# Fetching eight fields by byte offset, and later splits of two tables, in a recommendation kernel

## What was changed

One quad of tile 1, where there were two, is transposed before the first dots. The two late splits are done in halves, later: the first table's two halves after quad 3 of the first odd period, the second's in the even period after it. SyncE fetches one field in eight tiles, where there were seven. The ids of these fields have a buffer of their own on partition 0; VectorE multiplies all of them in place by 1024 (the bytes of a row), and SyncE loads 32 at a time and uses them as byte offsets into the table seen as bytes.

```diff
-FETCHED = (3, 5, 7, 9, 11, 13, 15)
-IDS_AT_ONCE = 8
+FETCHED = (3, 5, 6, 8, 10, 12, 14, 15)
+IDS_AT_ONCE = 32
-AHEAD_FIRST = 2
+AHEAD_FIRST = 1
...
-        onehot_at = -(-nc.sbuf_base // 32) * 32
-        fetch_ids = nc.alloc_sbuf_tensor_at("fetch_ids", [P, len(FETCHED), P], i32, offset=onehot_at
-                                            )[select_rows:select_rows + 1]
+        fetch_ids = sbuf("fetch_ids", [1, len(FETCHED), P], i32)
...
-            sp.wait_ge(fetch_ids_loaded, len(FETCHED) * DMA)
+            sp.wait_ge(fetch_bytes_ready, 1)
             for n, t in enumerate(FETCHED):
-                table = tables[fetched_field(t)]
+                table = tables[fetched_field(t)].rearrange("v w -> (v w)").bitcast(u8)
...
-                    for at, row in enumerate(own):
+                    for at, byte in enumerate(own):
                         s = first + at
-                        sp.dma_start(fetched[s:s + 1, n % 2, :], table[bass.ds(row, 1), :]
+                        sp.dma_start(fetched[s:s + 1, n % 2, :].bitcast(u8), table[bass.ds(byte, row_bytes)].unsqueeze(0)
                                      ).then_inc(fetched_loaded[n % 2], DMA)
...
-            def split_table(at):
+            def split_late(at, half):
 
                 n = (at + GATHERED[0]) % n_sel
-                dve.wait_ge(tables_high, (at + 1) * 2)
-                nc.vector.tensor_tensor(sel_low[:, n].rearrange("p c w -> p (c w)"), sel_raw[:, n, :],
-                                        sel_high[:, n].rearrange("p c w -> p (c w)").bitcast(f32), ALU.subtract
-                                        ).then_inc(tables_split, 1)
+                own = slice(half * half_pieces * piece_cols, (half + 1) * half_pieces * piece_cols)
+                dve.wait_ge(tables_high, at * 2 + half + 1)
+                nc.vector.tensor_tensor(sel_low[:, n].rearrange("p c w -> p (c w)")[:, own], sel_raw[:, n, own],
+                                        sel_high[:, n].rearrange("p c w -> p (c w)")[:, own].bitcast(f32),
+                                        ALU.subtract).then_inc(tables_split, 1)
+
+            def fetch_bytes():
+
+                assert max(tables[fetched_field(t)].shape[0] for t in FETCHED) * row_bytes <= 1 << 24
+                dve.wait_ge(fetch_ids_loaded, len(FETCHED) * DMA)
+                words = fetch_ids.rearrange("p n s -> p (n s)")
+                nc.vector.tensor_scalar(words, words, float(row_bytes), None, ALU.mult).then_inc(fetch_bytes_ready, 1)
...
                 emb(0)
-                if t == 1:
-                    split_table(head_tables)
                 build_onehot(early[1], 0)
                 build_onehot(early[1], 1)
                 emb(1)
-                if t == 1:
-                    split_table(head_tables + 1)
                 dots_copy(dve, 0, copy, t - 1, 1)
                 emb(2)
                 turn_dots(t - 1)
                 turn_copy(dve, 0, copy, t - 1)
                 emb(3)
+                if t == 1:
+                    for half in range(2):
+                        split_late(head_tables, half)
                 layer1_copy(dve, 0, bias_relu, t - 1)
...
                 build_onehot(after[0], 0)
+                if t == 2:
+                    split_late(head_tables + 1, 0)
                 layer1_copy(dve, 0, bias_relu, t - 1)
                 build_onehot(after[0], 1)
                 emb(3)
                 layer2_copy(dve, 0, bias_relu, t - 1)
+                if t == 2:
+                    split_late(head_tables + 1, 1)
+                build_onehot(after[1], 0)
                 y_copy(t - 1)
-                build_onehot(after[1], 0)
                 build_onehot(after[1], 1)
...
             for g in range(quads + 1, quads + AHEAD_FIRST):
                 emb_copy(dve, 0, copy, g)
+            fetch_bytes()
             dve.wait_ge(weights_loaded, 5 * DMA)
```

More of the change, by code:

```diff
@@ L52, in build @@
     f32, i32, u32, f32r = mybir.dt.float32, mybir.dt.int32, mybir.dt.uint32, mybir.dt.float32r
+    u8 = mybir.dt.uint8
     ALU, ACT = mybir.AluOpType, mybir.ActivationFunctionType
@@ L56, in build @@
     width = tables[0].shape[1]
+    row_bytes = width * 4
     ctx_width = dense_ctx.shape[1]
@@ L225, in ids_of @@
             return first_ids[:, i - GATHERED[0], :] if p == 0 else sel_ids[job_number(p, i) % 2][:]
-        onehot_at = -(-nc.sbuf_base // 32) * 32
         onehot = sbuf("onehot", [select_rows, SELECT_CHUNKS, pair_cols], f32r)
-        fetch_ids = nc.alloc_sbuf_tensor_at("fetch_ids", [P, len(FETCHED), P], i32, offset=onehot_at
-                                            )[select_rows:select_rows + 1]
-        assert len(FETCHED) * P <= SELECT_CHUNKS * pair_cols and select_rows < P
+        fetch_ids = sbuf("fetch_ids", [1, len(FETCHED), P], i32)
         row_numbers = sbuf("row_numbers", [select_rows, SELECT_CHUNKS])
@@ L255, in build @@
         fetch_ids_loaded = sem("fetch_ids_loaded")
+        fetch_bytes_ready = sem("fetch_bytes_ready")
         tables_loaded = [sem(f"tables_loaded{n}") for n in range(n_sel)]
@@ L338, in _ @@
                         fetch_ids[:, n, first:first + IDS_AT_ONCE], engines=[mybir.EngineType.SP], min_val=0,
-                        max_val=table.shape[0] - 1, skip_runtime_bounds_check_because="ids are rows of their table")
-                    for at, row in enumerate(own):
+                        max_val=(tables[fetched_field(t)].shape[0] - 1) * row_bytes, skip_runtime_bounds_check_because="ids are rows of their table")
+                    for at, byte in enumerate(own):
                         s = first + at
-                        sp.dma_start(fetched[s:s + 1, n % 2, :], table[bass.ds(row, 1), :]
+                        sp.dma_start(fetched[s:s + 1, n % 2, :].bitcast(u8), table[bass.ds(byte, row_bytes)].unsqueeze(0)
                                      ).then_inc(fetched_loaded[n % 2], DMA)
@@ L467, in select @@
                     pe.wait_ge(tables_high, (table_place(i) + 1) * 2)
-                    pe.wait_ge(tables_split, table_place(i) - head_tables + 1)
+                    pe.wait_ge(tables_split, (table_place(i) - head_tables + 1) * 2)
                 if half == 0:
@@ L917, in odd_period @@
                 emb(1)
-                if t == 1:
-                    high_table(head_tables + 1)
                 dots_copy(act, 1, copy, t - 1, 1)
@@ L928, in odd_period @@
                 emb(3)
+                if t == 1:
+                    high_table(head_tables + 1)
                 layer1_copy(act, 1, bias_relu, t - 1)
```

## The computation

```python
e = jnp.stack([tbl_0[ids[:, 0]], ..., tbl_31[ids[:, 31]]], axis=1)   # 2048 x 32 x 256
dots = jnp.einsum('bnd,bmd->bnm', e, e)[:, iu, ju]                   # i < j: 496 pairs
h = jnp.concatenate([dots, dense_ctx], axis=1)                       # 512
h = jnp.maximum(h @ W_top1 + b_top1, 0.0)                            # 512
h = jnp.maximum(h @ W_top2 + b_top2, 0.0)                            # 256
y = h @ W_top3
```

## The kernel as it stood

| what | value |
| --- | --- |
| time, median of 3 | 565.15 us (563.94 to 566.41) |
| profiled execution: its own time / its span | 564.15 us / 562.4 us |
| PE (TensorE) busy | 517.5 us (92%) |
| POOL (GpSimd) busy | 403.4 us (72%), 415 gathers, idle 123.8 us at "issue" |
| DVE (VectorE) busy | 373.7 us (66%) |
| ACT (ScalarE) busy | 282.1 us (50%) |
| SPq (SyncE's queue) fetches of single rows | 896, 64.3 to 535.3 us |
| PE busy in 200 to 300, 300 to 400, 400 to 500 us | 97.18, 98.71, 99.29 us |
| gathers issued in the same stretches | 80, 79, 79 |

### One profiled run, no edit

One profiled execution on the slowest core, in us unless ns is written; L12 is line 12 of the kernel. 1 busy time (PEld: TensorE's weight loads), 2 busy tenths in 40 slices (PEclk: granted clock), 3 DMA queues, 4 the chain that ended last, 5 costly groups with the idle time before them and its releaser, 6 DMA issues.

```text
span 562.4 us, 19477 instructions
## 1 busy us (share of the span) xinstructions
PE 517.5 (92%) x7276; PEld 496.6 (88%) x7276; DVE 373.7 (66%) x808; ACT 282.1 (50%) x425; POOL 403.4 (72%) x421
## 2 busy tenths in 40 slices
PE   0587979999999999999899999999999999999787
PEld 0486979999999999989899999999999999999776
DVE  1397567767776766857676767756776776765542
ACT  0596635634664365635564364634555446635441
POOL 6777877777777777777777777777777777777600
PEclk9999989999999999999999999999999999999888
DMA  8999544444434444443434444435534434343300
GB/s 175 263 254 296 127 116 111 119 121 115 128 112 117 133 118 117 115 125 109 124 112 115 131 119 122 119 110 130 126 108 118 124 116 124 109 124 110 104 3 1
DMA packets 37908, 70.62 MB, mean 126 GB/s; under 512 B 13831, under 2 KB 21022, under 8 KB 37814
## 3 DMA queue, kind: packets, MB, share of 16 engines
q0 software_dynamic: 19920, 54.42, 34.3%
q1 hardware_dynamic: 12250, 9.83, 7.2%
q10 hardware_dynamic: 5644, 5.12, 3.9%
HBM read 69.33 MB, written 0.01 MB: 123 GB/s over the span
## 4 chain that ended last, share of the span: by engine, by line
PE 42%; POOL 22%; SPq 19%; issue 11%; DVE 3%; DMA 3%; ACT 0%; DVEq 0%
POOL rows L365 22%; PE sel_ps L476 15%; PE gram_ps L412 8%; PE tr_ps L379 8%; SPq L342 7%; PE gram_ps L434 4%; SPq L308 3%; PE gram_ps L444 3%; SPq L337 2%; SPq L325 2%; DMA rows<-in_tbl,ids_sb 2%; SPq L307 1%; SPq L323 1%; PE sel_ps L412 1%; PE tr_ps L434 1%
## 5 line engine op out<-in xcount | busy, mean ns | idle before, releaser
L365 POOL DMA_INDIRECT rows<-in_tbl,ids_sb x415 | 402.7, 970 | 127.8 <-issue 123.8
L476 PE MATMUL sel_ps<-onehot,sel_high 125*128 125x256 f32 x720 | 182.0, 292 | 0.1
L476 PE MATMUL sel_ps<-onehot,sel_low 125*128 125x256 f32 x720 | 176.5, 284 | 0.0
L599 ACT COPY emb_t<-tr_ps 128x512 f32<-128x512 f32 (+2 forms) x112 | 122.8, 1100 | 90.3 <-PE tr_ps L379 87.8
L379 PE MATMUL tr_ps<-ident,rows 128*128 128x128 f32 x830 | 116.3, 282 | 30.4 <-DMA rows<-in_tbl,ids_sb 30.1
L599 DVE COPY emb_t<-tr_ps 128x512 f32<-128x512 f32 (+2 forms) x112 | 120.0, 1076 | 34.1 <-PE tr_ps L379 31.6
L476 PEld LDWEIGHTS sel_ps<-onehot,sel_high 125*128 125x128 f32 x720 | 138.9, 193 | 2.8 <-issue 1.8
L476 PEld LDWEIGHTS sel_ps<-onehot,sel_low 125*128 125x128 f32 x720 | 139.0, 193 | 0.0
L379 PEld LDWEIGHTS tr_ps<-ident,rows 128*128 128x128 f32 x830 | 95.4, 144 | 36.4 <-DMA rows<-in_tbl,ids_sb 17.4
L704 DVE TENSOR_SCALAR onehot<-sel_ids,row_numbers 125x256 fp32r<-125x256 int32 x328 | 100.6, 369 | 36.1 <-PE sel_ps L476 21.3
L412 PEld LDWEIGHTS gram_ps<-emb_t 128*64 128x64 f32 x3840 | 115.7, 138 | 8.0 <-issue 6.1
(11 more groups left out here) (52 smaller groups left out, 190.0 us busy)
## 6 DMA issues: line engine op xcount, KB each, us to landing
fetched<-in_tbl SPq DMA_DIRECT2D x896, 1.0 KB
rows<-in_tbl,ids_sb POOLq DMA_INDIRECT x415
sel_raw<-in_tbl SPq DMA_DIRECT2D x6, 896.0 KB
sel_ids<-in_ids_by_field ACTq DMA_DIRECT2D x39, 128.0 KB
w_sb<-in_W_top SPq DMA_DIRECT2D x1, 1024.0 KB
sel_raw<-in_tbl SPq DMA_DIRECT2D x6, 104.0 KB
dots_t<-in_ids_by_field SPq DMA_DIRECT2D x4, 128.0 KB, 13.3
w_sb<-in_W_top SPq DMA_DIRECT2D x1, 512.0 KB
```

What stands on the lines that cost most here:

```text
L365: pool.indirect_dma_start(out=rows[:, slot, :], out_offset=None, in_=tables[f], in_offset=bass.IndirectOffsetOnAxis(ap=ids_sb[:, t, f:f + ...
L476: last = nc.tensor.matmul(sel_ps[j % 2][:, h, :], table[:, i, c, h * P:(h + 1) * P], onehot[:, c, :], start=(h == c == 0 and table is sel_ ...
L599: copy(emb_t[t % PAIR][:, h, :, first:first + count].rearrange("p (g s) f -> p f s g", s=QUAD), tr_ps[h][g % 2][:, 0:count, :].rearrange(" ...
```

## A guess before measuring

GpSimd was taken to set the pace until 430.98 us, then TensorE, until SyncE's last field ends at 536.46 us. Sum: 565.15 - 1.8 (wait) - about 1.2 (clock) = 562.2 us, range 560.0 to 564.9.

## On the chip

New time over old: 0.9838, so faster.

The changed kernel takes 555.64 us (median of 4 runs, 554.35 to 557.24), the kernel before, run beside it, 564.58 us. The ratio is 0.9838, with a 95% interval of 0.9801 to 0.9875: 8.9 us, or 1.6%, faster. The profiled execution took 554.35 us with a span of 552.5 us (before: 564.15 and 562.4 us).

A forecast was written before the change was run, and what follows sets the result against it.

The forecast's parts named there:

- SyncE's cost: SyncE's row fetches: 47 to 55 us a field instead of about 67, so eight need 376 to 440 of 470 us.
- The forecast's bound for the longer loads: SyncE's id loads: four in place of sixteen save up to 12 us a field.
- The worth of the wait: End of SyncE's last field: TensorE's 1.76 us wait for it goes, booked as 1.8 us.
- GpSimd's pace as a constant: GpSimd's gathers: one every 1.25 us without a pause; count unchanged up to 431 us, so the eighth field pays nothing.
- The clock: Dots after the wait: 5.50 us against 3.88 elsewhere; up to 1.6 us more possible, about 1.2 us in the sum.
- The front: Start: VectorE begins some 2.5 us later, two 2.3 us splits leave its path, GpSimd's pace absorbs the rest.
- The feared slow route: SyncE's fetches: one-byte type costs 0.45 us a row, kernel about 584 us; slower by over 0.5% given 0.09.
- TensorE's busy share: TensorE from 200 to 500 us: busy 98 to 99%, its work the same after the change.

## Afterwards

### Why the prediction was right in its direction and far too small

The forecast was 562.2 us, in a range of 560.0 to 564.9, 3 us faster; the kernel took 555.64 us against 564.58, 8.9 us faster. The forecast added up 1.8 us for a wait of TensorE and about 1.2 us for TensorE's clock, and put everything else at nothing. Along the two profiles, whose spans differ by 9.9 us, the wait gave 1.8 us, the clock in the tail about 3.5 us, and 4.8 us were gained ahead of both, by the start of tile 13's first layer (491.50 us before, 486.71 us after).

The main cause is that SyncE's row fetches no longer set the end. Before, SyncE issued without a pause until 535.3 us, and the last tile's last row landed at 536.5 us. With the old fetching put back into the changed kernel it took 563.73 us, the time of the kernel before (ratio 1.0000, 0.9970 to 1.0030): TensorE stood 5.43 us for that row and took 2.5 us more for the dots behind it, at a granted clock of 0.50, the level of 1.2 GHz. With the new addressing and loads but the old seven fields it took 555.49 us (0.9858, 0.9772 to 0.9944). These two differ in SyncE's pace (67 us a field against 51), in VectorE's multiplication of the ids with its wait and in the buffer of the ids, and by 8.2 us. And when the changed kernel addressed its eight fields by row number again (62 us a field), they ended at 560 us and it took 589.47 us.

The faster fetching is needed, but it is not shown to be enough: alone in the kernel before it took 561.90 us, an interval that includes no gain (0.9926 to 1.0002). The other parts of the change are the front (one quad instead of two ahead of the first dots, and the late splits in halves and later) and VectorE's order (in the even periods a half of the one-hot is built before the copy of y, where it was built after it).

**SyncE's cost: right.** The forecast was 47 to 55 us a field; it is 51. The wait of 1.76 us went. Of the 3.9 us saved per 32 rows (16.6 to 12.75), the variant with row numbers, which also loads 32 ids at a time and takes 15.6 us, puts 2.8 on the byte offsets and 1.0 on the longer loads. The forecast's bound for the longer loads, 12 us a field, was above its own rows: twelve loads less at 0.82 us are 9.8 us. They saved about 4.

**The worth of the wait: this step failed.** The forecast booked SyncE's pace at the 1.76 us that TensorE waited. That wait is only the distance to the next limit as things then stood. The rest of the change moves that limit earlier: with the front and the order but the old fetching, tile 14's first layer starts at 524.58 us where it started at 528.39. With SyncE at its old pace the wait just grows, to 4.7 us when VectorE's order alone was changed and to 5.43 us with order and front, and the time stays (ratios 1.0013 and 1.0000). So the parts do not add: the fetching alone gave 2.2 us, the order alone and the order with the front nothing, each within its interval of nothing, and all three 8.9 us.

**GpSimd's pace as a constant: this step failed.** The forecast said that a gather takes 1.25 us and that up to 431 us the count of gathers is the same, so it put GpSimd's part at nothing. GpSimd was not uniform: nine gathers took 1.5 to 2.8 us in place of 0.95, beside the two long splits and, in seven even periods, beside a one-hot half that VectorE started right behind the copy of y. Beside the splits in halves no gather of the changed kernel takes more than 1.12 us (1.69 us with the old fetching put back and 1.52 us with row numbers, one each), and the new order removes the seven others: GpSimd's last gather starts 8.3 us earlier, 1.25 us of it for the missing gather. With the order alone put back, six such delays return and the last gather is 3.4 us later; the kernel then took 557.25 us, 1.6 us more, which the intervals do not resolve. The forecast also passed over the swap of these two VectorE operations, one moved line of the diff. The count itself was right at 431 us, but ahead of tiles 7, 9 and 11 the new list has fetched one field more. The eighth field is not needed for the gain: with seven it took 555.49 us, though that interval would hide a few microseconds.

The Trainium skill, "GPSIMD Engine Reference", section "Specifications", states that GpSimd's SBUF interfaces are shared with VectorE and that contention arises with VectorE's two-port modes and with instructions of two SBUF inputs. For the split, which has two such inputs, the trace agrees: 2.3 us of it stretched a gather to 2.82 us. A one-hot half, four instructions that each read one tensor, also stretched one, 1.12 us of it to 1.76 us; whether these run in such a mode no row here shows. Who gives way is not settled either. Where VectorE started inside a gather, its four instructions took 1.18 to 1.36 us in the changed kernel and the gather 0.95; in the kernel before, two gathers that started ahead of the one-hot half (177.78 and 500.30 us) were stretched to 1.53 us, and the half took its 1.12 us.

**The clock: right in kind, too small.** The forecast allowed 1.2 us for dots that ran slowly after the wait. They fell from 5.50 to 3.95 us, as hoped; but tile 14's and tile 15's first layers also fell, from 5.37 to 3.84 and from 5.44 to 3.81 us (granted clock in these three stretches 0.57 to 0.58 before, near the level of 1.2 GHz, and 1.00 after, from 525 us on):

```profile
528.39 5.37 PE L434 MATMUL gram_ps<-dots_t,w_sb 128*128 128x128 f32 x32
551.49 5.44 PE L434 MATMUL tr_ps<-rows,w_sb 128*128 128x128 f32 x32 [0.55 <-ACT rows L649]
```

Together 4.7 us, where the forecast had 1.2; about 1.2 us are paid back by the one stretch at the low level that remains, which now lies ahead of tile 14's first layer (from the packed dots to that layer 2.6 us, where it was 1.4). The dots' share is shown to hang on the wait: with the old fetching put back they took 6.48 us. For the two first layers the cause is only argued. The pauses ahead of the last one are alike in both kernels; it took 3.81 us in the four profiles whose fetching was new and in time (the changed kernel, the fetching alone, seven fields, the order put back), and also with the old fetching put back, but 5.44 us with the order alone changed and with row numbers.

**The front: this step failed too.** The forecast was that VectorE starts 2.5 us later, that the splits leave its path, and that GpSimd's pace absorbs what remains. VectorE's copy of the first dots starts at 63.45 us, 1.3 us later than before (62.16) and 2.9 us later than in the changed kernel with the old fetching, which does not wait for these ids (60.52). TensorE, which with one quad less ahead starts its dots at 51.40 us where it was 56.31, stands 5.24 us for that copy; the clock falls (0.59 in 66 to 72 us) and the next dots take 6.25 us for 3.95. Tile 0's first layer still starts 0.6 us earlier than before, since the splits are out of the way; with the old fetching in the changed kernel it starts 5.3 us earlier (73.35). Such an early front is indeed absorbed: the 5.3 us are 0.9 us at tile 7, behind a wait of 2.82 us for gathered rows and slow dots after it. A late one is not: with the new fetching alone, where the long splits stay in VectorE's path, tile 0's first layer starts 4.1 us later than before and tile 14's still 3.7 us later, as GpSimd stood 2.44 and 2.56 us for row buffers that TensorE freed late. With the new front beside the same fetching and the old order these two waits are 0.52 and 0.44 us, and the kernel took 557.25 us in place of 561.90, at the edge of what the intervals resolve. The wait for the ids is left in the changed kernel, and no run here put it elsewhere.

The feared slow route, a one-byte type that makes fetches dearer, did not come: an issue takes 228 ns where it took 225. The forecast's 98 to 99% for TensorE's busy share from 200 to 500 us was 97 to 99% in its own rows, which changes nothing in the sum.

### What to carry to other kernels

A short wait for a second limiter says how far away it is now, not what it is worth: before pricing a change of several parts, ask of each part alone which other engine's finish would catch it, because parts that free one limit each pay only together. Look at the spread of a steady engine's instruction times as well as at their mean; a few long ones at a fixed place in the period point to a neighbour, and exchanging two of its operations may end them. An engine that issues one transfer a row is paced by its register work too: here loading ids in larger blocks and doing the multiplication elsewhere took a quarter off each field (67 to 51 us). And do not count on an engine that sets the pace to absorb a delay at the start: here the delay was kept where it also held up the buffers of that engine.

### What the runs showed of the hardware that was not expected

A load of eight ids from SBUF into SyncE's registers took 0.81 us and one of 32 ids 2.12 us, so 24 more registers cost 1.3 us. A register multiplication is listed at 37 ns, yet without it, and with a byte offset, 32 rows took 2.85 us less (15.6 to 12.75), 89 ns a row. TensorE's pauses of the same cause and nearly the same length, while tile 14's dots are packed (3.3 us before, 3.4 us after), were both followed by the lower clock level, but at different places: behind the start of tile 14's first layer before (clock 0.57 in 528 to 532 us), ahead of it after (0.57 in 521 to 525 us). What decides that, these traces do not show.
